# One part of a fused decoder layer on one core: B and C of the state-space stage convolved element by element behind their projection

## The chip, the cores and the metric

The kernel runs on one core of one Trainium2 chip. The metric is the time of one execution on the device in microseconds (us); of several runs the median is given. TensorE (PE) multiplies matrices out of SBUF into PSUM and loads its weights beside that (PEld); VectorE (DVE), ScalarE (ACT) and GpSimd (POOL) work element by element, and SyncE (SP) issues most transfers.

## What is computed

The reference is one decoder layer on x of shape (32, 128, 128), in float32: a state-space mixer, an attention over a second input, and a mixture of eight experts, each followed by a residual and a layer norm. What matters here is the head of the mixer:

```python
zxbcdt = u @ W_in
z, xBC, dt = jnp.split(zxbcdt, (D_INNER, D_INNER + CONV_DIM), axis=-1)
dt = jax.nn.softplus(dt + dt_bias)
xBC = jax.nn.silu(depthwise_conv(xBC, conv_w, conv_b))[:, :l, :]
x, B, C = jnp.split(xBC, (D_INNER, D_INNER + NGROUPS * D_STATE), axis=-1)
```

The depthwise convolution has four taps over time and looks back only: each channel at time s is a weighted sum of the projection at s, s-1, s-2 and s-3, plus a bias. x has 256 channels (two heads of 128), B and C have 64 each. After the scan, `y = (y + D x) * z` is normed by its mean square and multiplied by W_out.

## The kernel before, in words

All 32 sequences of 128 steps are loaded at once as `x_nat`, and each is turned into `xT` (channels on partitions) on TensorE. A short opening prepares weights. Then the state-space stage runs over 16 pairs of sequences; attention and the experts follow, and the change doesn't touch them.

Every engine runs its own list of instructions in its own order, written out by hand, and semaphores with counts tie the lists together. In each list the function `body(n, p, nxt, nxt2, turn)` is the work of a round n, in which the engine finishes pair n and starts pair n+1; `pairs` (line 380) runs two bodies, a loop of six turns with two bodies each, and the last two bodies. p is the parity of n and picks one of two buffers. j = 0, 1 is the sequence within the pair.

The work of a pair, by functions:
- `hi` (line 1024, ScalarE) rounds xT to `xh`, and `lo` (line 1271, VectorE) leaves the rest in `xl`: x as the sum of two reduced parts. Weights are split the same way, so that one product costs three matmuls.
- `front_bc` (line 715, TensorE) gives B and C of both sequences with the convolution inside: the projection weights were multiplied by each tap in advance (`wconv`, line 1251), so four taps with three matmuls each, on x shifted by 0 to 3 steps, and a bias matmul add up in bank 0. `front_x` (line 735) does the same for x, `front_z` (line 726) is a plain projection of six matmuls.
- SiLU is done as half of v(1 + tanh(v/2)): `tanh_bc` (line 1041) and `tanh_x` (line 1051) on ScalarE, `gate_bc` (line 1296) and `gate_x` (line 1305) on VectorE. `xdt_step` (line 1055, ScalarE) multiplies x by its step size.
- `ua_step` (line 571, GpSimd) and `seg` (line 745, TensorE) make the decay between any two steps and the product of B and C; `e_step` (ScalarE) takes the exponential, `w_step` (line 1311, VectorE) multiplies, `skip_step` (line 578, GpSimd) adds D on the diagonal. `yy` (line 759, TensorE) applies the result `w_sb` to `xdt`.
- `y_step` (line 1318, VectorE) multiplies by z, `sq_step` (ScalarE) squares, `sum_heads` (line 588, GpSimd) adds two heads, and `oo` (line 771, TensorE) multiplies by W_out and sums the squares, into columns 0 to 127 and column 128 of bank 7.
- `o_step` (line 1326, VectorE) copies both out of PSUM, `rms_step` (line 593, GpSimd) takes the power -1/2, and in the next round `ln_first` (line 1339, VectorE) makes the residual `xr` and its statistics, `ln_rstd` (line 597, GpSimd) another power, and `ln_norm` (line 1347, VectorE) the normed rows.

The order of VectorE in a round is: w_step 0, gate_bc(n+1), w_step 1, ln_first(n-1), y_step 0, gate_x(n+1, 0), y_step 1, o_step 0, lo(n+2), gate_x(n+1, 1), ln_norm(n-1), o_step 1. In the round n = 14, and in the round 15 behind its first y_step, `split_qk` prepares attention. The order of ScalarE is: e_step 0, tanh_bc(n+1), e_step 1, z_copy(n+1), sq_step 0, tanh_x and xdt_step (n+1, 0), sq_step 1, hi(n+2), tanh_x and xdt_step (n+1, 1). GpSimd: ua_step(n+1, 0), skip_step 0, ua_step(n+1, 1), skip_step 1, sum_heads 0, ln_rstd(n-1), sum_heads 1, rms_step(n). TensorE: seg 0, front_bc(n+1), seg 1, front_z(n+1), yy 0, front_x(n+1, 0), yy 1, oo 0, front_x(n+1, 1), oo 1.

Of the kernel before, what the change touches and what calls it, by code (L numbers as in the profile page):

```python
# [37 lines left out]
PREP = 24  # L38
# [6 lines left out]
def build(nc, t, out):  # L45
# [15 lines left out]
    with ExitStack() as ctx:  # L61
# [72 lines left out]
        cb = sb("cb", [P, CC])  # L134
        cb_part = [sb(f"cb_part{i}", [P, CC], BF16) for i in range(3)]
        cb_rest = sb("cb_rest", [P, CC])
        cb_rows = sb("cb_rows", [P, CC], BF16)
# [30 lines left out]
        pr = [[sb(f"pr{p}{j}", [P, D]) for j in range(2)] for p in range(2)]  # L168
# [30 lines left out]
        cw = sb("cw", [P, TAPS, CC])  # L199
        wconv = sb("wconv", [P, TAPS, CC])  # L200
        xT = sb("xT", [P, NB, S])
        wconv_h = sb("wconv_h", [P, TAPS, CC], F32R)
        wconv_l = sb("wconv_l", [P, TAPS, CC], F32R)
# [61 lines left out]
        s_aprep = sem("act_prep")  # L265
# [7 lines left out]
        t_bc_r, z_ev, t_x_r = sem("t_bc_r"), sem("z_ev"), sem2("t_x_r")  # L273
        bc_gated, x_gated, xdt_r = sem("bc_gated"), sem2("x_gated"), sem2("xdt_r")
# [3 lines left out]
        o_ps, o_ev, sq_added = sem2("o_ps"), sem2("o_ev"), sem2("sq_added")  # L278
# [16 lines left out]
        c3, rw_ld, rw_t = sem("consts3"), sem("rw_loaded"), sem("rw_turned")  # L295
# [215 lines left out]
        def _(pool):  # L511
# [148 lines left out]
        def _(pe):  # L660
# [21 lines left out]
            pe.transpose(bank[5][:, 0:NE], rw_nat[:, :], ident[0:NE, 0:NE]).then_inc(rw_t, 1)  # L682
# [333 lines left out]
        def _(act):  # L1016
# [5 lines left out]
            act.wait_ge(s_w, 16 * 7)  # L1022
            nc.scalar.activation(a_neg[:, :], a_log[:, :], ACT.Exp).then_inc(s_aprep, 1)
# [16 lines left out]

            def tanh_bc(n):
                act.wait_ge(bc_ps, n + 1)
                nc.scalar.activation(t_bc[:, :], bank[0][:, 0:2 * S], ACT.Tanh, scale=0.5).then_inc(t_bc_r, 1)
# [48 lines left out]
            act.wait_ge(rw_t, 1)  # L1092
            nc.scalar.activation(rw_T[:, :], bank[5][:, 0:NE], ACT.Copy).then_inc(s_wTr, 1)
            act.wait_ge(s_dt, 4)
            tanh_bc(0)
# [140 lines left out]
        def _(dve):  # L1236
# [8 lines left out]
            dve.wait_ge(s_w, 16 * 7)  # L1245
# [41 lines left out]
            dve.wait_ge(s_aprep, 1)  # L1287
# [7 lines left out]

            def gate_bc(n, p):
# [29 lines left out]
            def o_step(n, p, j):  # L1326
                dve.wait_ge(o_ps[j], n + 1)
                nc.vector.tensor_copy(pr[p][j][:, :], bank[7][:, 0:D])
                nc.vector.tensor_scalar(ss_eps[p][:, j:j + 1], bank[7][:, D:D + 1], EPS, None, ALU.add).then_inc(o_ev[j], 1)

# [33 lines left out]

            gate_bc(0, 0)
# [3 lines left out]
            def body(n, p, nxt, nxt2, turn):  # L1369
                before_it = not isinstance(n, int) or n  # L1370
                w_step(n, 0)
                if nxt:
                    gate_bc(n + 1, 1 - p)
                w_step(n, 1)
                if before_it:
                    ln_first(n - 1, 1 - p)
# [7 lines left out]
                if nxt2:  # L1384
                    lo(n + 2, p)
# [6 lines left out]
                o_step(n, p, 1)  # L1392
# [244 lines left out]
```

## Time and profile before

| | us |
|---|---|
| median of 3 runs (lowest, highest) | 767.82 (767.24, 767.98) |
| the profiled execution | 767.41 |
| its span, first to last instruction | 765.6 |
| TensorE busy in it, matmuls | 666.7 |
| VectorE busy | 469.3 |
| ScalarE busy | 368.6 |
| GpSimd busy | 289.7 |

The opening lies before 31 us of the span, the state-space stage between there and about 201, then attention and the experts. "Busy" is time within instructions; a matmul's recorded time overlaps the next one's. In the rows below, a timeline line has the start in us, the time in us, engine, line, operation, tile written, tiles read, and in brackets the engine's idle time before it with what ended it.

### The profile page before, as it was taken

To read this page: it belongs to the slowest core of one execution; us is meant where nothing else is said; L and a number is where in the kernel's file an instruction comes from. 1 tells how busy PE (TensorE), PEld (TensorE's weight loads), DVE (VectorE), ACT (ScalarE), POOL (GpSimd) and SP (SyncE) were. 2 spreads that over 40 slices of the span, in tenths; PEclk is the share of its full clock that TensorE was granted. 3 is DMA by queue.
4 is the path that set the end of the run, shared out by engine and by line. 5 is a ranking of instruction groups with operands and counts; after the bars stand their busy time and mean duration, and the time that the engine had idled before them with its cause. 6 is when DMAs were issued, how large, how long until landed. Compare 5 with 4: busy or idle time off the path is not lost.

```text
span 765.6 us, 22082 instructions
## 1 busy us (share of the span) xinstructions
PE 666.7 (87%) x7006; PEld 579.1 (76%) x7070; DVE 469.3 (61%) x1697; ACT 368.6 (48%) x925; POOL 289.7 (38%) x456
## 2 busy tenths in 40 slices
PE   5999999999599999999999998769999999999930
PEld 5998888888477777777777777648888888888820
DVE  3656666666656777777777786564454544444435
ACT  2454444445144544544455445365555554555516
POOL 8455565554200322222332232422333433433433
PEclk9999999999799999999999999689999999999975
DMA  7899996000675445445555440361111111111145
GB/s 199 132 187 181 179 179 120 0 0 14 160 197 130 118 121 136 126 126 132 134 140 132 112 105 16 108 200 40 41 45 45 41 43 47 41 41 48 31 144 203
DMA packets 116617, 80.30 MB, mean 105 GB/s; under 512 B 42072, under 2 KB 105440, under 8 KB 116576
## 3 DMA queue, kind: packets, MB, share of 16 engines
q1 hardware_dynamic: 111072, 68.68, 41.1%
q0 software_dynamic: 4352, 8.99, 4.0%
q10 hardware_dynamic: 1152, 2.10, 0.7%
q8 instruction: 25, 0.41, 0.2%
q14 instruction: 16, 0.13, 0.1%
HBM read 40.06 MB, written 37.57 MB: 101 GB/s over the span
## 4 chain that ended last, share of the span: by engine, by line
PE 67%; DVE 13%; issue 8%; ACT 5%; DMA 3%; SPq 1%; DVEq 1%; ACTq 0%; POOL 0%; POOLq 0%
PE bank L994 13%; PE bank L1010 8%; PE bank L1001 5%; PE bank L848 3%; PE bank L741 3%; PE bank L722 3%; PE bank L849 3%; PE bank L826 3%; PE bank L860 3%; PE bank L844 2%; PE bank L864 2%; DVE xr L1343 2%; PE bank L778 2%; ACT f_o L1229 2%; DVE stats L1334 2%
## 5 line engine op out<-in xcount | busy, mean ns | idle before, releaser
L1147 ACT ACTIVATE pT<-bank 128x512 f32<-128x512 f32 x128 | 76.4, 597 | 70.6 <-PE bank L849 66.6
L1400 DVE TENSOR_REDUCE mx<-bank 128x4 f32<-128x512 f32 x128 | 86.4, 688 | 37.2 <-PE bank L826 20.9
L994 PE MATMUL bank<-w_all,xeh 128*128 x288 | 108.9, 419 | 0.1
L330 POOL TENSOR_TENSOR spare_pool<-minus_half 1x1 f32<-1x1 f32 x88 | 16.1, 183 | 207.5 <-DVE y_out L1572 118.1
L645 POOL DMA_INDIRECT parts<-y_out,part_i x72 | 70.8, 983 | 31.8 <-issue 30.5
L1010 PE MATMUL bank<-w_all,hT 128*128 x576 | 76.3, 275 | 0.9 <-DVE y_out L1572 0.9
L848 PE MATMUL bank<-stack 72*128 72x128 bf16 x512 | 73.7, 221 | 2.2 <-issue 0.2
L849 PE MATMUL bank<-nm_T,sel_max 128*128 128x128 bf16 x512 | 73.6, 221 | 0.0
L1010 PEld LDWEIGHTS bank<-w_all,hT 128*128 128x128 f32 x576 | 70.0, 192 | 1.3 <-issue 1.3
L625 POOL DMA_INDIRECT slots<-row,slot_i x64 | 62.7, 979 | 19.5 <-issue 19.2
L1565 DVE TENSOR_TENSOR hid<-sg,bank 128x512 f32<-128x512 f32 x72 | 49.5, 688 | 29.3 <-ACT sg L1216 26.4
L994 PEld LDWEIGHTS bank<-w_all,xeh 128*128 128x128 f32 x288 | 54.7, 190 | 11.2 <-issue 0.8
L1221 ACT ACTIVATE hT<-bank 128x512 f32<-128x512 f32 x72 | 43.0, 597 | 41.6 <-PE bank L1001 41.6
L849 PEld LDWEIGHTS bank<-nm_T,sel_max 128*128 128x128 bf16 x512 | 50.6, 99 | 15.6 <-issue 0.6
L826 PE MATMUL bank<-stack 72*128 72x128 bf16 x512 | 50.8, 222 | 9.8 <-DVE mx L1400 4.2
L994 PE MATMUL bank<-w_all,xel 128*128 x144 | 56.9, 395 | 0.0
L826 PEld LDWEIGHTS bank<-stack 72*128 72x128 bf16 x512 | 40.4, 99 | 16.2 <-issue 1.4
L1001 PEld LDWEIGHTS bank<-ident,hid 128*128 128x128 f32 x288 | 34.3, 140 | 22.5 <-issue 15.4
L1001 PE MATMUL bank<-ident,hid 128*128 128x128 f32 x288 | 44.0, 275 | 8.2 <-issue 8.2
L848 PEld LDWEIGHTS bank<-stack 72*128 72x128 bf16 x512 | 50.4, 98 | 0.3
L1209 ACT ACTIVATE xeh<-bank 128x128 fp32r<-128x128 f32 x72 | 20.0, 277 | 60.3 <-DVE y_out L1572 58.8
L599 POOL TENSOR_TENSOR v_eps<-mv,eps_pool 128x2 f32<-128x2 f32 x32 | 6.4, 198 | 110.7 <-DVE mv L1337 110.7
(256 smaller groups left out, 1799.2 us busy)
## 6 DMA issues: line engine op xcount, KB each, us to landing
stack<-scr SPq DMA_DIRECT2D x192, 96.0 KB
slots<-pad_rows SPq DMA_DIRECT2D x8, 2145.0 KB, 31.9
xs_in<-slots SPq DMA_DIRECT2D x72, 65.0 KB, 1.8
y_in<-parts SPq DMA_DIRECT2D x16, 256.0 KB, 5.6
scr<-qk_part SPq DMA_DIRECT2D x16, 192.0 KB, 2.3
scr<-qk_part SPq DMA_DIRECT2D x32, 96.0 KB, 2.4
x_nat<-in_x_dram SPq DMA_DIRECT2D x8, 256.0 KB, 4.7
a_in<-x_nat SPq DMA_DIRECT2D x16, 128.0 KB
```

The costliest lines, as they stand in the source:

```text
L625: nc.gpsimd.indirect_dma_start(out=slots, out_offset=bass.IndirectOffsetOnAxis(ap=slot_i[p][:, 2 * j + k:2 * j + k + 1], axis=0), in_=row[ ...
L645: nc.gpsimd.indirect_dma_start(out=parts, out_offset=bass.IndirectOffsetOnAxis(ap=part_i[q][:, 0:1], axis=0), in_=y_out[q][:, :], in_offse ...
L826: last = pe.matmul(b[:, q * P:(q + 1) * P], stack[p][0][:, j, h, :], stack[p][1][:, j, h, :], start=False, stop=(q == HG - 1))
L848: pe.matmul(o, stack[p][1][:, j, h, :], stack[p][0][:, j, h, :], start=False, stop=False)
L849: last = pe.matmul(o, sel_max[:, h, :], nm_T[j][:, :], start=False, stop=(q == HG - 1))
L994: last = pe.matmul(b[:, :], xx[q][:, :], mine[:, w + part, :], start=(z_ == 0), stop=(z_ == 2))
L1001: last = pe.transpose(bank[3][:, c * P:(c + 1) * P], hid[q % 2][:, c * P:(c + 1) * P], ident[:, :])
L1010: last = pe.matmul(bank[4][:, 0:D], hT[q % 2][:, c * P:(c + 1) * P], mine[:, 0, c * P:(c + 1) * P], start=(c == 0), stop=(c == FC - 1))
L1147: nc.scalar.activation(pT[j][:, g, :], bank[4 + g % 2][:, :], ACT.Exp, scale=HD ** -0.5).then_inc(p_r, 1)
L1221: nc.scalar.activation(hT[q % 2][:, :], bank[3][:, :], ACT.Copy).then_inc(m_hT, 1)
L1400: nc.vector.tensor_reduce(mx[j][:, HG * g:HG * g + HG], bank[2 + g % 2][:, :].rearrange("p (h k) -> p h k", h=HG), AX_X, ALU.max).then_inc ...
L1565: nc.vector.tensor_tensor(hid[q % 2][:, :], sg[q % 2][:, :], bank[2][:, :], ALU.mult).then_inc(m_hid, 1)
```

## The change

- B and C are projected without the convolution: front_bc becomes three matmuls with the new split weights `wbc_h` and `wbc_l`, and no bias matmul. The convolution follows on the 128 x 256 result: ScalarE's `last_tap` reads bank 0 and writes `conv_bc` = tap 3 times the projection plus bias, and VectorE's `other_taps` adds the three shifted products, each waiting for the one before. `tanh_bc` and `gate_bc` read `conv_bc` in SBUF instead of bank 0.
- ScalarE rounds x (`hi`) first in a round, not behind the second square.
- The low part of x goes from VectorE (`lo`) to GpSimd, behind the second skip_step, for all pairs but the first two.
- The projection is copied out of bank 7 by ScalarE (`copy_pr`, once for j = 0 behind the second square, once for j = 1 at the round's end) and not by VectorE's `o_step`; the small addition of epsilon goes to GpSimd's `rms_step`, in front of the power.
- VectorE's order becomes: w_step 0, w_step 1, y_step 0, other_taps(n+1), ln_first(n-1), y_step 1, gate_x(n+1, 0), gate_bc(n+1), gate_x(n+1, 1), ln_norm(n-1). In ScalarE's, tanh_bc(n+1) moves behind tanh_x(n+1, 0), and last_tap(n+1) takes its old place.
- In the opening, the tap weights of x alone are multiplied out (256 columns in place of 384), the B and C weights are split, two small strided loads (`tap_bc`, `cb_bc`) are issued on SP's queue behind cb, and one semaphore between ScalarE and VectorE goes.

```diff
+            with nc.allow_non_contiguous_dma(reason="640 numbers, once"):
+                sp.dma_start(tap_bc[:, :], t["L0_attn_conv_w"][:, 0, DI:CC].rearrange("k c -> c k")).then_inc(s_w, 16)
+                sp.dma_start(cb_bc[:, :], t["L0_attn_conv_b"][DI:CC, None]).then_inc(s_w, 16)
...
             def rms_step(n, p):
-                pool.wait_ge(o_ev[1], n + 1)
+                pool.wait_ge(pr_r, 2 * n + 2)
+                nc.gpsimd.tensor_tensor(ss_eps[p][:, :], pr[p][:, :, D], eps_pool[:, :], ALU.add).then_inc(rg_r, 1)
+                pool.wait_ge(rg_r, 2 * n + 1)
...
+                if nxt2:
+                    pool.wait_ge(split_hi, n + 3)
+                    nc.gpsimd.tensor_tensor(xl[p][:, :, TAPS - 1:TAPS - 1 + S], xT[:, bass.ds(n * 2 + 4, 2), :],
+                                            xh[p][:, :, TAPS - 1:TAPS - 1 + S].bitcast(F32), ALU.subtract).then_inc(split_lo, 1)
                 sum_heads(n, 0)
...
-                wait(pe, bc_gated, n)
+                wait(pe, bc_conv, 3 * n)
                 o = bank[0][:, 0:2 * S]
-                pe.matmul(o, cb_rows[:, DI:CC], ones_rows[:, :], start=True, stop=False)
-                for k in range(TAPS):
-                    for wt, xx in ((wconv_h, xh), (wconv_h, xl), (wconv_l, xh)):
-                        last = pe.matmul(o, wt[:, k, DI:CC], xx[p][:, :, k:k + S], start=False,
-                                         stop=(k == TAPS - 1 and wt is wconv_l))
+                for q, (wt, xx) in enumerate(((wbc_h, xh), (wbc_h, xl), (wbc_l, xh))):
+                    last = pe.matmul(o, wt[:, :], xx[p][:, :, TAPS - 1:TAPS - 1 + S], start=(q == 0), stop=(q == 2))
...
-                if j == 0:
-                    wait(pe, o_ev[1], n)
-                else:
-                    pe.wait_ge(o_ev[0], n + 1)
+                wait(pe, pr_r, 2 * n + j)
...
+            def last_tap(n):
+                act.wait_ge(bc_ps, n + 1)
+                wait(act, bc_gated, n)
+                nc.scalar.activation(conv_bc[:, :, :].rearrange("p b s -> p (b s)"), bank[0][:, 0:2 * S], ACT.Identity, bias=cb_bc[:, 0:1],
+                                     scale=tap_bc[:, TAPS - 1:TAPS]).then_inc(bc_tap, 1)
...
+            def copy_pr(n, p, j):
+                act.wait_ge(o_ps[j], n + 1)
+                if not isinstance(n, int) or n >= 2:
+                    act.wait_ge(ln_x, 2 * n - 2)
+                nc.scalar.activation(pr[p][:, j, :], bank[7][:, 0:D + 1], ACT.Copy).then_inc(pr_r, 1)
...
+                if nxt2:
+                    hi(n + 2, p)
                 e_step(n, 0)
                 if nxt:
-                    tanh_bc(n + 1)
+                    last_tap(n + 1)
...
                     tanh_x(n + 1, 0)
+                    tanh_bc(n + 1)
                     xdt_step(n + 1, 1 - p, 0)
                 sq_step(n, 1)
+                copy_pr(n, p, 0)
...
                     tanh_x(n + 1, 1)
                     xdt_step(n + 1, 1 - p, 1)
...
+                copy_pr(n, p, 1)
...
+            def other_taps(n):
+                dve.wait_ge(bc_tap, n + 1)
+                u = bank[0][:, 0:2 * S].rearrange("p (b s) -> p b s", b=2)
+                for q in range(1, TAPS):
+                    if q > 1:
+                        dve.wait_ge(bc_conv, 3 * n + q - 1)
+                    nc.vector.scalar_tensor_tensor(out=conv_bc[:, :, q:S], in0=u[:, :, 0:S - q], scalar=tap_bc[:, TAPS - 1 - q:TAPS - q],
+                                                   in1=conv_bc[:, :, q:S], op0=ALU.mult, op1=ALU.add).then_inc(bc_conv, 1)
...
                 w_step(n, 0)
-                if nxt:
-                    gate_bc(n + 1, 1 - p)
                 w_step(n, 1)
-                if before_it:
-                    ln_first(n - 1, 1 - p)
                 y_step(n, p, 0)
                 if not nxt:
                     split_qk(1, 1)
                 if nxt:
+                    other_taps(n + 1)
+                if before_it:
+                    ln_first(n - 1, 1 - p)
+                y_step(n, p, 1)
+                if nxt:
                     gate_x(n + 1, 0)
-                y_step(n, p, 1)
-                o_step(n, p, 0)
-                if nxt2:
-                    lo(n + 2, p)
+                    gate_bc(n + 1, 1 - p)
                 if nxt:
                     gate_x(n + 1, 1)
                 if before_it:
                     ln_norm(n - 1, 1 - p, 0)
                 if nxt and not nxt2:
                     split_qk(0, 0)
-                o_step(n, p, 1)
```

## Rows read from the trace of the kernel before

**Rows 1.** The span and the mean granted clock.
```profile
core 0: 765.6 us, clock 0.960
```

**Rows 2.** Windows: length, busy us (PE, PEld, DVE, ACT, POOL), granted clock, DMA.
```profile
96.00:106.00 10.00, 9.24 (x78) 8.79 (x77) 6.66 (x23) 4.68 (x14) 5.93 (x9) 1.00 1.25 178
...
191.00:196.00 5.00, 2.28 (x17) 2.01 (x17) 4.89 (x16) 1.28 (x5) 2.92 (x6) 1.00 0.56 146
...
201.00:206.00 5.00, 2.98 (x17) 1.88 (x18) 3.28 (x8) 0.00 (x0) 0.00 (x0) 0.50 0.59 130
```

**Rows 3.** The chain of waits, 92 to 114 us: start, time, what.
```profile
101.26 0.36 DVE y_sb L1323
...
105.95 1.46 PE bank L722 x12
...
111.31 0.36 DVE y_sb L1323
```

**Rows 4.** Groups of instructions, 92 to 182 us: busy us, mean ns | idle before, releaser.
```profile
L1343 DVE SCALAR_TENSOR_TENSOR xr<-pr,r_gate,x_nat 128x128 f32<-128x128 f32 x18 | 13.7, 798 | 0.0
...
L767 PE MATMUL bank<-w_sb,xdt 128*128 128x128 f32 x72 | 12.5, 297 | 7.7 <-DVE y_sb L1323 7.0
...
L591 POOL TENSOR_TENSOR sq_sum<-sq_sb 128x128 f32<-128x128 f32 x18 | 8.2, 456 | 19.7 <-ACT sq_sb L1073 19.7
```

**Rows 5.** The timeline of the opening, SyncE's queue and TensorE.
```profile
3.80 0.47 SPq L401 DMA_DIRECT2D nscale<-n_L_attn_norm_scale_dram  x1
...
6.33 6.25 SPq L405 DMA_DIRECT2D x_nat<-in_x_dram  x6
...
12.56 0.71 PEld L668 LDWEIGHTS bank<-ident,x_nat 128*128 128x128 f32 x4 [2.97 <-DMA x_nat<-in_x_dram]
```

**Rows 6.** The timeline of the first pair.
```profile
32.00 0.28 ACT L1091 ACTIVATE wq_T<-bank 128x128 f32<-128x128 f32 x1
...
39.22 0.73 POOL L580 TENSOR_TENSOR w_sb<-w_sb,d_diag 128x256 f32<-128x256 f32 x1 [0.72 <-DVE w_sb L1314]
...
40.76 0.42 DVE L1323 TENSOR_TENSOR y_sb<-z_sb,bank 128x256 f32<-128x256 f32 x1
```

**Rows 7.** The timeline of one round in the loop.
```profile
92.33 0.42 DVE L1308 SCALAR_TENSOR_TENSOR x_s<-t_x,bank 128x256 f32<-128x256 f32 x1 [0.76 <-ACT t_x L1053]
...
92.66 0.41 DVE L1323 TENSOR_TENSOR y_sb<-z_sb,bank 128x256 f32<-128x256 f32 x1
...
92.89 0.70 ACT L1060 ACTIVATE xdt<-x_s,dt_half 128x128 f32<-128x128 f32 x2 [0.59 <-DVE x_s L1308]
...
93.49 0.40 ACT L1073 ACTIVATE sq_sb<-y_sb 128x256 f32<-128x256 f32 x1
...
93.80 0.40 ACT L1027 ACTIVATE xh<-xT 128x256 fp32r x1
...
94.57 0.38 ACT L1053 ACTIVATE t_x<-bank 128x256 f32<-128x256 f32 x1 [0.37 <-PE bank L741]
...
94.99 0.42 DVE L1308 SCALAR_TENSOR_TENSOR x_s<-t_x,bank 128x256 f32<-128x256 f32 x1 [0.21 <-ACT t_x L1053]
...
96.27 0.71 POOL L595 TENSOR_TENSOR r_gate<-ss_eps,minus_half 128x2 f32<-128x2 f32 x1 [1.84 <-DVE ss_eps L1329]
...
96.95 1.04 POOL L575 TENSOR_TENSOR ua<-upto,dt_parts 128x512 fp32r<-128x512 f32 x1
...
97.95 0.73 POOL L580 TENSOR_TENSOR w_sb<-w_sb,d_diag 128x256 f32<-128x256 f32 x1
...
102.55 0.19 POOL L599 TENSOR_TENSOR v_eps<-mv,eps_pool 128x2 f32<-128x2 f32 x1
...
102.82 0.71 POOL L601 TENSOR_TENSOR r_ln<-v_eps,minus_half 128x2 f32<-128x2 f32 x1
```

**Rows 8.** The timeline of the stage's end, VectorE.
```profile
192.60 0.42 DVE L1323 TENSOR_TENSOR y_sb<-z_sb,bank 128x256 f32<-128x256 f32 x1
...
197.97 0.61 DVE L1343 SCALAR_TENSOR_TENSOR xr<-pr,r_gate,x_nat 128x128 f32<-128x128 f32 x2 [0.82 <-POOL r_gate L595]
...
199.12 0.15 DVE L1337 BATCH_NORM_AGGREGATE mv<-stats 128x2 f32<-128x6 f32 x1
```

More of the change, by code:

```diff
@@ L37 @@
 POOL1 = 18
-PREP = 24
+PREP = 26
 C2N = 9
@@ L133, in build @@
         wz_l = sb("wz_l", [P, DI], F32R)
[L134 to L137, printed above, removed]
+        cb = sb("cb", [P, DI])
+        cb_part = [sb(f"cb_part{i}", [P, DI], BF16) for i in range(3)]
+        cb_rest = sb("cb_rest", [P, DI])
+        cb_rows = sb("cb_rows", [P, DI], BF16)
+        wbc_h = sb("wbc_h", [P, 2 * NS], F32R)
+        wbc_l = sb("wbc_l", [P, 2 * NS], F32R)
+        tap_bc = sb("tap_bc", [P, TAPS])
+        cb_bc = sb("cb_bc", [P, 1])
+        conv_bc = sb("conv_bc", [P, 2, S])
         w_out = sb("w_out", [P, NH, D])
@@ L166, in build @@
         sq_sum = [sb(f"sq_sum{j}", [P, S]) for j in range(2)]
-        pr = [[sb(f"pr{p}{j}", [P, D]) for j in range(2)] for p in range(2)]
+        pr = [sb(f"pr{p}", [P, 2, D + 1]) for p in range(2)]
         ss_eps = [sb(f"ss_eps{p}", [P, 2]) for p in range(2)]
@@ L198, in build @@
         own.append(first)
-        cw = sb("cw", [P, TAPS, CC])
-        wconv = sb("wconv", [P, TAPS, CC])
+        cw = sb("cw", [P, TAPS, DI])
+        wconv = sb("wconv", [P, TAPS, DI])
         xT = sb("xT", [P, NB, S])
-        wconv_h = sb("wconv_h", [P, TAPS, CC], F32R)
-        wconv_l = sb("wconv_l", [P, TAPS, CC], F32R)
+        wconv_h = sb("wconv_h", [P, TAPS, DI], F32R)
+        wconv_l = sb("wconv_l", [P, TAPS, DI], F32R)
         first.close()
@@ L273, in build @@
         t_bc_r, z_ev, t_x_r = sem("t_bc_r"), sem("z_ev"), sem2("t_x_r")
+        pr_r = sem("projection_copied")
+        bc_tap, bc_conv = sem("bc_first_tap"), sem("bc_convolved")
         bc_gated, x_gated, xdt_r = sem("bc_gated"), sem2("x_gated"), sem2("xdt_r")
@@ L1021, in _ @@
                                      ACT.Copy).then_inc(s_xT, 1)
-            act.wait_ge(s_w, 16 * 7)
-            nc.scalar.activation(a_neg[:, :], a_log[:, :], ACT.Exp).then_inc(s_aprep, 1)
+            act.wait_ge(s_w, 16 * 9)
+            nc.scalar.activation(a_neg[:, :], a_log[:, :], ACT.Exp)
             def hi(n, p):
@@ L1039, in _ @@
             nc.scalar.preload_act_table_set("exp_and_others")
+            def last_tap(n):
[3 more added lines that the diff above has]
+                                     scale=tap_bc[:, TAPS - 1:TAPS]).then_inc(bc_tap, 1)
             def tanh_bc(n):
-                act.wait_ge(bc_ps, n + 1)
-                nc.scalar.activation(t_bc[:, :], bank[0][:, 0:2 * S], ACT.Tanh, scale=0.5).then_inc(t_bc_r, 1)
+                act.wait_ge(bc_conv, 3 * n + 3)
+                nc.scalar.activation(t_bc[:, :], conv_bc[:, :, :].rearrange("p b s -> p (b s)"), ACT.Tanh, scale=0.5).then_inc(t_bc_r, 1)
             def z_copy(n, p):
@@ L1091, in _ @@
                 nc.scalar.activation(dst, src, ACT.Copy).then_inc(s_wTr, 1)
-            act.wait_ge(rw_t, 1)
+            act.wait_ge(s_wT, 5)
             nc.scalar.activation(rw_T[:, :], bank[5][:, 0:NE], ACT.Copy).then_inc(s_wTr, 1)
             act.wait_ge(s_dt, 4)
+            last_tap(0)
             tanh_bc(0)
@@ L1301, in gate_bc @@
                     last = nc.vector.scalar_tensor_tensor(out=dst, in0=t_bc[half:half + NS, :], scalar=1.0,
-                                                          in1=bank[0][half:half + NS, 0:2 * S], op0=ALU.add, op1=ALU.mult)
+                                                          in1=conv_bc[half:half + NS, :, :].rearrange("p b s -> p (b s)"),
+                                                          op0=ALU.add, op1=ALU.mult)
                 last.then_inc(bc_gated, 1)
@@ L1324, in y_step @@
                                         bank[6][:, 0:NH * S].rearrange("p (h s) -> p h s", h=NH), ALU.mult).then_inc(y_r[j], 1)
[L1326 to L1329, printed above, removed]
             def ln_stats(n, p, base):
@@ L1339, in ln_first @@
             def ln_first(n, p):
-                dve.wait_ge(rg_r, n + 1)
+                dve.wait_ge(rg_r, 2 * n + 2)
                 for j in range(2):
-                    nc.vector.scalar_tensor_tensor(out=xr[p][j][:, None, :], in0=pr[p][j][:, None, :], scalar=r_gate[p][:, j:j + 1],
+                    nc.vector.scalar_tensor_tensor(out=xr[p][j][:, None, :], in0=pr[p][:, j:j + 1, 0:D], scalar=r_gate[p][:, j:j + 1],
                                                    in1=x_nat[:, bass.ds(n * 2 + j, 1), :], op0=ALU.mult, op1=ALU.add).then_inc(ln_x, 1)
@@ L1363, in split_qk @@
                 nc.vector.tensor_tensor(part[2], rest, part[1], ALU.subtract).then_inc(q_st, 1)
+            other_taps(0)
             gate_bc(0, 0)
```

21 lines of the change are left out of this document (9 added, 12 removed).

## The prediction, made before the changed kernel was run

> **What bounds the kernel now.** The profiled execution took 767.41 us, 1.8 more than its span of 765.6 [rows 1]; it lies 0.4 (0.05%) under the median of the runs, 767.82, and the sum is made against it. First I looked where the diff works: only in the opening and in the sixteen rounds of the state-space stage. The windows [rows 2] show that stage at full granted clock, TensorE busy for 9.24 of 10 us and no other engine over 6.7. The chain of waits [rows 3] puts one y_step 10.05 after the other, and between them stand both PE and DVE: TensorE issues about 9 us of matmuls per round and then stops for y_step(n, 0). The groups [rows 4] say why: 7.7 us of idle time ahead of the yy matmuls, 7.0 of it on y_sb. That y_step stands behind ln_first, whose two xr instructions take 798 ns each, though alone the pair is through in 0.61 [rows 8]: they have two SBUF inputs and run beside GpSimd. So the round is a close race, and what decides is the order of each engine's instructions. The timeline [rows 5 to 8] gives the durations.
>
> **The change, part by part.**
>
> *TensorE.* front_bc falls from 13 matmuls to 3; twelve take 1.46 [rows 3], so ten give 1.2 us per round, if nothing else ends later.
>
> *The ring that the new order closes.* I follow the diff's order from the copy of a projection to the next one. Each step is the start of one row to the start of its successor.
> 1. copy_pr(n, 1) on ScalarE: 0.28, the 128x128 copy out of PSUM [rows 6]; GpSimd wakes 0.08 later (v_eps ends at 102.74, r_ln starts at 102.82 [rows 7]): 0.36.
> 2. rms_step's new add has v_eps's shape: 0.19 + 0.08 = 0.27.
> 3. r_gate to the next ua: 0.68. 4. ua to skip_step: 1.00 [rows 7].
> 5. skip_step to y_step(n, 0), through the yy matmuls: 39.22 to 40.76, 1.54 [rows 6].
> 6. y_step to the first tap: 0.33 (x_s to y_sb [rows 7]).
> 7. Three taps. They have w_sb's kind of operands, one in PSUM, and x_s's size: 0.42. Each waits for the one before; no row of the loop shows VectorE waiting for itself, so I take 0.04, as from t_x to x_s [rows 7]. 0.46 + 0.46 + 0.33 = 1.25.
> 8. ln_first(n-1) now stands here. GpSimd has by then ua, skip_step, the moved low part and the sum of squares in a row, and the sum has just begun: 0.2 of waiting for it (bounds 0, and a whole sum, 0.46 [rows 4]).
> 9. ln_first alone: 197.97 to 199.12, and 0.08 for the last aggregate: 1.23 [rows 8].
> 10. y_step(n, 1): 0.33. 11. gate_x(n+1, 0) to xdt: 0.56. 12. xdt to square: 0.60. 13. square to copy_pr(n, 0): 0.31 [rows 7].
> 14. copy_pr(n, 0) to tanh_x(n+1, 1): 0.19, the copy's 0.28 less the overlap of 0.09 that the square shows.
> 15. tanh_x to gate_x(n+1, 1): 0.42. 16. gate_x to xdt: 0.56. 17. xdt to copy_pr(n, 1): 0.60.
>
> The sum is 10.43 for a round that takes 10.05 now. Nothing in it is TensorE's but the yy matmuls: the 1.2 us freed fall into a wait. In the same laying out TensorE finishes front_z about 1.7 us before w_sb is ready, and stands again ahead of oo(n, 1), which now needs copy_pr(n, 0). The copies stand on ScalarE behind both xdt steps, GpSimd's rms_step behind the copies, and ua(n+1, 0) and skip_step(n, 0) behind rms_step.
>
> *What costs nothing in a round, and its cover.* Rounding x first in the round (0.31) delays e_step(n, 0), but skip_step(n, 0) waits a full ua longer, about 1.0; without that cover it would cost 0.31. The first tap on ScalarE, at most 0.6, delays w_step(n, 1), which has about 1.9 until y_step. The low part on GpSimd (skip_step's shape, 0.73) delays the sum by less than yy(n, 1) takes to arrive. gate_bc, now with two SBUF inputs, may wait for GpSimd's 0.71 power; it lies between y_step and gate_x(n+1, 1), which waits some 0.5 longer for its tanh. o_step's removal from VectorE (about 0.9 with the low part 0.43) is what the taps refill.
>
> *Opening.* Two more loads on SP's queue stand ahead of the x loads of group 2, 0.47 each by nscale's issue; TensorE stood still for that load (PEld 2.97) and runs without a break afterwards [rows 5]: +0.9. Bounds: 0, as cw and cb carry a third less, and 1.9. VectorE's preparation shrinks and gains two splits, hidden behind TensorE's transposes. The first B and C path then has 0.6 + 3 x 0.46 + tanh and two gates before gate_x(0, 0); ScalarE's xdt(0, 1) and the third rounding come after it, ahead of e_step(0, 0). Laid out from the end of the weight copies, at 32.9, the first y_step comes at 41.55 in place of 40.76 [rows 6]: +0.8.
>
> *Sum.* From y_step(0, 0) to y_step(15, 0) it is now 40.76 to 192.60 [rows 6, 8], 151.8. Then: 15 x 10.43 = 156.4; less 0.9 in the first round, which has no ln_first (1.43, of which about 0.5 goes to waiting for TensorE's front_x); plus 1.0 in the last but one, whose copies for attention stand ahead of copy_pr(14, 1): 156.5. That is +4.7. Behind y_step(15, 0), ln_first(14) now stands ahead of y_step(15, 1), its 1.23 in full, and the extra add 0.27 comes again: +1.5. With 0.9 + 0.8 for the opening: +7.9, and attention starts on this chain. 767.4 + 7.9 = 775.3.
>
> *Bounds of the unknown.* High: taps 0.06 dearer each for a scalar from SBUF, a whole sum waited for: 10.87, +6.6: 782. Low: no wait at the port, taps at 0.33 + 0.04, no later opening: about 10.0, 768.
>
> **The port rule.** The low part goes from VectorE to GpSimd, and gate_bc becomes an instruction with two SBUF inputs. The rows show xr waiting beside ua (1.04) and skip_step (0.73): 798 ns on the mean in place of about 300, half an instruction each [rows 4, 7, 8]. By the Trainium skill, "SBUF — State Buffer", section "SBUF: two separate sides", whichever of the two starts first holds the shared pair for its whole instruction and the other fully blocks. I keep the 0.2; the strict rule makes a rival.
>
> **Rivals.**
> - *TensorE stays the bound (faster).* y_step(n, 0) loses ln_first ahead of it, the wait of 7.0 us in the groups goes, and the ring, if shorter than I lay it, does not close: the round is 10.05 - 1.2 = 8.85, the sum 767.4 - 15 x 1.2 + 1.7, about 751. For it: TensorE's 9.24 of 10. Against: seventeen steps, fifteen with a row. It decides from a ring under 10.0, so about 0.4 of the steps would have to be missing. 0.18 for all that lies under 766.
> - *No change.* The same ring at its low bounds, 10.0, with the opening hidden: about 768. 0.10.
> - *A whole instruction at the port.* xr waits for a whole sum, and gate_bc for a whole power: step 8 is 0.46, the ring 10.69, +3.9: 779. 0.08. This is what the Trainium skill's page says, and no row yet bears it out to the end.
> - *TensorE's clock falls.* It would idle about 2.7 us of 10.4. With 2.28 of 5 us busy the granted clock was still 1.00 between 191 and 196, and 0.50 (1.2 GHz) between 201 and 206, behind a longer stretch of little work [rows 2]. At half clock its 7.8 us of issue become 15.6 per round: 15 x 5.2 = +78, 845. 0.04, as the rows show much idler stretches at full clock.
>
> **How the numbers follow.** The forecast, slower by the ring: 0.60, its own range 768 to 782. Slower in all: 0.60 + 0.08 + 0.04 = 0.72. A measurement of this kernel can tell about 0.2%, 1.5 us, from no change: same 0.10, faster 0.18. The range of 766 to 782 reaches below the low bound of the sum and leaves out the rest of the faster case (about 0.14) and the clock (0.04).
>
> **What would show it.** Right: y_sb instructions of j = 0 stand 10.4 apart; ua starts as r_gate ends and r_gate's operands come from the copy; TensorE waits for w_sb over 1 us ahead of yy(n, 0) and for the copy ahead of oo(n, 1); xr stands directly behind the third tap; ScalarE's square waits behind xdt. Wrong: y_sb under 10.0 apart with TensorE unbroken from seg to oo; or taps that take well over 0.5; or a granted clock under 1.00 in the stage.

## The result and the profile after

The changed kernel takes 777.09 us (median of 4 runs, 774.35 to 777.87) against 767.53 for the kernel before on the same chip: ratio 1.0119, 95% interval 1.01 to 1.0139. It is 1.2% slower; 775.3 was forecast, in a range of 766 to 782.

The profiled execution is the fastest of the four, 774.35, 2.7 (0.35%) under the median. The first reduction of attention (mx) starts at 200.87 before and at 210.04 after: +9.17, and the medians differ by +9.56. That the profiled execution shows less (774.35 against 767.41, +6.9) is decided behind the stage, for the most part where attention hands over to the experts: between 450 and 500 us the windows give it a granted clock of 0.99 and the kernel before 0.86. So in what follows the stage is read by the start of mx and by y_step to y_step, and whole kernels by their medians.

One round of the kernel before by windows, from y_step to y_step; the columns are those of [rows 2]:

```profile
101.24:111.31 10.07, 9.15 (x75) 8.69 (x75) 6.84 (x24) 4.71 (x13) 5.94 (x9) 1.00 1.19 183
```

And of the changed kernel, one round in the middle of the stage and the last-but-one pair's round:

```profile
102.31:112.68 10.37, 7.95 (x67) 7.50 (x66) 6.20 (x21) 5.37 (x16) 6.76 (x12) 1.00 1.25 183
...
185.24:199.96 14.72, 11.87 (x80) 10.89 (x78) 7.86 (x24) 7.16 (x19) 5.72 (x10) 0.88 0.10 22
```

TensorE is busy for 7.95 us in place of 9.15: it has lost its 1.2 us, and the round, 10.05 on the mean before, became 0.32 longer. No engine is busy for nearly the whole round any more. The groups of the changed kernel between 92 and 182 us say what each waits for (busy, mean ns | idle before, releaser).

```profile
L1358 DVE TENSOR_TENSOR y_sb<-z_sb,bank 128x256 f32<-128x256 f32 x18 | 7.6, 421 | 15.6 <-PE bank L778 15.6
...
L1373 DVE SCALAR_TENSOR_TENSOR xr<-pr,r_gate,x_nat 128x128 f32<-128x128 f32 x18 | 5.9, 368 | 0.0
...
L1335 DVE SCALAR_TENSOR_TENSOR b_sb<-t_bc,conv_bc 64x256 f32<-64x256 f32 x9 | 3.7, 410 | 0.0
...
L603 POOL TENSOR_TENSOR ss_eps<-pr,eps_pool 128x2 f32<-128x2 f32 x9 | 1.7, 191 | 12.9 <-ACT pr L1120 12.9
...
L1074 ACT ACTIVATE xdt<-x_s,dt_half 128x128 f32<-128x128 f32 x36 | 12.5, 394 | 20.1 <-DVE x_s L1343 20.1
...
L786 PE MATMUL bank<-w_out,y_sb 128*128 128x128 f32 x72 | 11.9, 288 | 9.8 <-ACT pr L1120 9.8
L778 PE MATMUL bank<-w_sb,xdt 128*128 128x128 f32 x68 | 11.1, 286 | 9.7 <-POOL w_sb L588 9.7
```

Read as a circle: TensorE (L778) waits for GpSimd's w_sb, GpSimd (L603) for ScalarE's copy pr, ScalarE (L1074) for VectorE's x_s, VectorE (L1358) for TensorE. Before, TensorE's wait ahead of yy was for y_sb [rows 4]; that wait is gone and xr fell from 798 to 368 ns, but where 7.7 us of idle time stood ahead of yy, 9.7 now stand there and 9.8 ahead of oo (L786). The timeline of one round shows the circle step by step, first VectorE's part, then ScalarE's, then GpSimd's and the next y_step:

```profile
102.31 0.42 DVE L1358 TENSOR_TENSOR y_sb<-z_sb,bank 128x256 f32<-128x256 f32 x1 [1.64 <-PE bank L778]
102.64 1.50 DVE L1327 SCALAR_TENSOR_TENSOR conv_bc<-bank,tap_bc,conv_bc 128x254 f32<-128x254 f32 x3
104.06 0.67 DVE L1373 SCALAR_TENSOR_TENSOR xr<-pr,r_gate,x_nat 128x128 f32<-128x128 f32 x2
...
105.34 0.42 DVE L1358 TENSOR_TENSOR y_sb<-z_sb,bank 128x256 f32<-128x256 f32 x1
105.68 0.41 DVE L1343 SCALAR_TENSOR_TENSOR x_s<-t_x,bank 128x256 f32<-128x256 f32 x1
...
106.24 0.69 ACT L1074 ACTIVATE xdt<-x_s,dt_half 128x128 f32<-128x128 f32 x2 [1.64 <-DVE x_s L1343]
106.84 0.40 ACT L1087 ACTIVATE sq_sb<-y_sb 128x256 f32<-128x256 f32 x1
107.15 0.25 ACT L1120 ACTIVATE pr<-bank 128x129 f32<-128x129 f32 x1
107.31 0.37 ACT L1067 ACTIVATE t_x<-bank 128x256 f32<-128x256 f32 x1
...
107.71 0.42 DVE L1343 SCALAR_TENSOR_TENSOR x_s<-t_x,bank 128x256 f32<-128x256 f32 x1 [0.85 <-ACT t_x L1067]
...
108.27 0.69 ACT L1074 ACTIVATE xdt<-x_s,dt_half 128x128 f32<-128x128 f32 x2 [0.60 <-DVE x_s L1343]
108.87 0.26 ACT L1120 ACTIVATE pr<-bank 128x129 f32<-128x129 f32 x1
...
109.21 0.19 POOL L603 TENSOR_TENSOR ss_eps<-pr,eps_pool 128x2 f32<-128x2 f32 x1 [1.43 <-ACT pr L1120]
109.47 0.71 POOL L605 TENSOR_TENSOR r_gate<-ss_eps,minus_half 128x2 f32<-128x2 f32 x1
110.15 1.04 POOL L583 TENSOR_TENSOR ua<-upto,dt_parts 128x512 fp32r<-128x512 f32 x1
111.15 0.72 POOL L588 TENSOR_TENSOR w_sb<-w_sb,d_diag 128x256 f32<-128x256 f32 x1
...
112.68 0.42 DVE L1358 TENSOR_TENSOR y_sb<-z_sb,bank 128x256 f32<-128x256 f32 x1 [1.79 <-PE bank L778]
```

Start to start these are 0.33, 1.42, 1.28, 0.34, 0.56, 0.60, 0.31, 0.16, 0.40, 0.56, 0.60, 0.34, 0.26, 0.68, 1.00, 1.53: 10.37, the round.

Where the 9.17 us came from: the first y_step 41.33 in place of 40.76, +0.57; the first round 9.39 for 10.24, -0.85; thirteen rounds 134.52 for 130.55, +3.97; the last but one 14.72 for 11.05, **+3.67**; behind it +1.8. The 14.72 was not foreseen in that size. TensorE's timeline there (L752 is front_x):

```profile
189.88 0.63 PE L710 MATMUL bank<-ident,a_in 128*128 128x128 f32 x4 [2.69 <-DVE c_sb L1335]
190.35 0.61 PE L786 MATMUL bank<-w_out,y_sb 128*128 128x128 f32 x4
...
191.29 0.28 PE L752 MATMUL bank<-wconv_l,xh 128*128 128x256 f32 x1
191.41 0.38 PE L752 MATMUL bank<-wconv_h,xh 128*128 128x256 f32 x1
191.58 0.42 PE L752 MATMUL bank<-wconv_h,xl 128*128 128x256 f32 x1
191.80 0.42 PE L752 MATMUL bank<-wconv_l,xh 128*128 128x256 f32 x1
...
193.29 1.05 PE L719 MATMUL bank<-a_T,wq_T 128*128 128x256 f32 x2
```

front_tr(0, 0) (L710), the first transpose of attention, waits for the last gate_bc, which the change put behind gate_x on VectorE. oo(14, 0) and front_x(15, 1) are queued behind it. After this stop of 2.69 us the matmuls come 0.21 apart in place of 0.12: the granted clock is at the lower of its levels, 1.2 GHz (0.50 between 192 and 194 us).

### The profile page after: what moved, and what is told of

Same layout as the page of the kernel before. It is cut to its first block, busy times and chain, and to the rows that moved or that the text cites. A ratio compares the mean times of both kernels' runs of the same rounds, so it can differ in the third digit from the quotient of the medians.

```text
span 772.6 us, 21962 instructions
## 1 busy us (share of the span) xinstructions
PE 656.5 (85%) x6909; PEld 561.3 (73%) x6910; DVE 462.9 (60%) x1669; ACT 380.3 (49%) x973; POOL 301.3 (39%) x486
## 4 chain that ended last, share of the span: by engine, by line
PE 59%; DVE 13%; issue 11%; ACT 7%; POOL 4%; DMA 3%; SPq 1%; DVEq 1%; ACTq 1%; POOLq 0%
PE bank L1002 13%; PE bank L1018 8%; PE bank L1009 5%; PE bank L857 3%; PE bank L856 3%; PE bank L852 3%; PE bank L831 3%; PE bank L868 3%; PE bank L834 3%; PE bank L872 2%; DVE conv_bc L1327 2%; PE bank L719 2%; ACT f_o L1253 2%; PE bank L778 2%; DVE stats L1364 2%
## 5 line engine op out<-in xcount | busy, mean ns | idle before, releaser
L831 PE MATMUL bank<-mask_q,ident_bf 128*128 128x512 bf16 x128 | 50.4, 394 | 7.8 <-DVE mx L1428 4.6
```

Of the source, the lines that this page charges most:

```text
L831: pe.matmul(b[:, :], ident_bf[:, :], mask_q[:, :, :], start=True, stop=False)
```

## The experiments

The theory is the prediction's ring: the order of the copies, powers and taps on three engines closes a circle, and TensorE is not in it but for yy. The rivals: TensorE still sets the round; contention between VectorE and GpSimd does; VectorE's or GpSimd's sum of work does. "Round" below is y_step to y_step in the middle of the stage; mx is the start of attention's first reduction in the profiled run. e1 to e4, e5 to e8 and e9 with e10 were each run on one chip beside runs of the kernel before, whose medians were 767.41, 767.03 and 766.54; they differ by 1 us, so a difference between kernels of two groups is uncertain by that much, beside the spread of their runs.

| kernel | median us | ratio to before (95%) | round | mx |
|---|---|---|---|---|
| before | 767.53 | 1 | 10.05 | 200.87 |
| the change | 777.09 | 1.0119 (1.01 to 1.0139) | 10.37 | 210.04 |
| e1 ten idle matmuls | 778.98 | 1.0148 (1.0122 to 1.0174) | 10.38 | 212.00 |
| e2 transpose waits for taps | 774.89 | 1.0093 (1.0076 to 1.011) | 10.37 | 207.32 |
| e3 taps first | 769.11 | 1.0014 (0.9996 to 1.0032) | 9.74 | 201.41 |
| e4 copies first | 764.38 | 0.9961 (0.9945 to 0.9976) | 9.22 | 194.14 |
| e5 skip first | 772.36 | 1.0066 (1.0047 to 1.0086) | 9.88 | 205.12 |
| e6 copies on VectorE | 769.94 | 1.0048 (1.0026 to 1.007) | 9.92 | 202.86 |
| e7 low part on VectorE | 779.90 | 1.0174 (1.0128 to 1.0219) | 10.65 | 214.57 |
| e8 all orders | 744.23 | 0.9709 (0.9668 to 0.975) | 8.10 | 176.16 |
| e9 convolution alone | 786.48 | 1.0248 (1.0223 to 1.0273) | 11.15 | 222.98 |
| e10 all orders, ten idle matmuls | 754.41 | 0.9836 (0.9815 to 0.9856) | 8.93 | 189.65 |

**e1: is TensorE in the ring?**

```diff
                 o = bank[0][:, 0:2 * S]
+                for k in range(10):
+                    pe.matmul(o, wbc_h[:, :], xh[p][:, :, TAPS - 1:TAPS - 1 + S], start=True, stop=True)
```

> Gives front_bc ten more matmuls whose result the following three overwrite, so TensorE issues per round what it issued before the change (ten at 0.12 us). Ring theory (the round of 10.36 us is closed by the copies, GpSimd's powers and VectorE's taps, and TensorE waits in it): the round stays at 10.36 and the time is that of the change plus at most 1.5 us for the first pair's own front_bc, 776 to 779. Rival, TensorE still sets a part of the round: each round longer by up to 1.2, 16 x 1.2 = +19, about 796.

Measured: round 10.38, median +1.9 us, of which 1.26 is the first y_step (42.59 for 41.33). The groups of e1 show where the ten matmuls went; the idle time ahead of yy fell from 9.7 to 0.9 and nothing came later:

```profile
L788 PE MATMUL bank<-w_out,y_sb 128*128 128x128 f32 x72 | 11.9, 288 | 9.8 <-ACT pr L1122 9.8
L780 PE MATMUL bank<-w_sb,xdt 128*128 128x128 f32 x72 | 11.9, 287 | 0.9 <-POOL w_sb L588 0.9
```

TensorE does not set this round. In the order of the change, the ten matmuls saved are worth nothing in a round; ahead of the first y_step they are worth 1.26 us.

**e2: the long last round.**

```diff
                 if isinstance(n, int) and n == 0:
-                    pe.wait_ge(bc_gated, NPAIR)
+                    pe.wait_ge(bc_conv, 3 * NPAIR)
```

> The first transpose of attention, front_tr(0, 0), waits for the last tap of pair 15 (the last reader of bank 0) instead of for gate_bc(15), which no longer reads bank 0. Theory: the last-but-one round is 14.72 us long instead of about 11.4 because TensorE stands 2.69 us at that wait with oo(14, 0) and front_x(15, 1) queued behind it, and then runs at half clock: 2 to 3.7 us less than the change, 773.4 to 775. Rival, the long last round comes from the copies for attention on ScalarE (copy_aT, first_part, copy_v ahead of copy_pr(14, 1)): within 0.5 us of the change, 776.6 to 777.6.

Measured: the last-but-one round is 11.47 in place of 14.72, the granted clock in it 1.00 in place of 0.88, the median 2.2 us under the change. So most of the +3.67 is this wait, which nothing needs any longer (gate_bc no longer reads the bank that the transpose overwrites), with the lower clock that followed it. The copies for attention on ScalarE, which I had in mind, stand in e2's trace for 0.87 us between the last xdt_step and copy_pr(14, 1) (192.28 to 193.15), and the round is 11.47 with them, 11.4 by the forecast.

**e3: the taps where VectorE stands idle.**

```diff
                 w_step(n, 1)
+                if nxt:
+                    other_taps(n + 1)
                 y_step(n, p, 0)
...
-                if nxt:
-                    other_taps(n + 1)
                 if before_it:
                     ln_first(n - 1, 1 - p)
```

> VectorE runs other_taps(n+1) ahead of y_step(n, 0), where it stands idle 1.8 us, instead of behind it. Ring theory: the ring loses the three taps (1.3 to 1.5 us with the step into them) until the next chain closes at about 9.9 us: 15 x 0.4 to 0.6 less, 767 to 771. Rival, the taps cost the same wherever they stand, since VectorE's sum of work or the contention with GpSimd sets the round: within 2 us of the change, 775 to 779. Rival, w_step is late behind the taps and y_step waits for them: slower than the change.

Measured: round 9.74, 8.0 us under the change. The same instructions cost 0.63 us less per round in the other place; VectorE's sum of work is not the bound.

**e4: the copies ahead of the xdt steps.**

```diff
                     tanh_bc(n + 1)
-                    xdt_step(n + 1, 1 - p, 0)
                 sq_step(n, 1)
                 copy_pr(n, p, 0)
+                if nxt:
+                    xdt_step(n + 1, 1 - p, 0)
...
                     tanh_x(n + 1, 1)
+                copy_pr(n, p, 1)
+                if nxt:
                     xdt_step(n + 1, 1 - p, 1)
...
-                copy_pr(n, p, 1)
```

> ScalarE copies the projection ahead of the xdt steps: copy_pr(n, 0) ahead of xdt_step(n+1, 0), copy_pr(n, 1) ahead of xdt_step(n+1, 1). Ring theory: the ring loses xdt (0.60) twice and the waits of xdt for gate_x (0.56) twice, and the next chain closes at about 9.0 to 9.3 us: 15 x 1.1 to 1.4 less, 756 to 761, faster than the kernel before. Rival, the bound is the port shared by VectorE and GpSimd or TensorE's own order: at most 5 us less than the change, 772 to 777.

Measured: round 9.22, inside the 9.0 to 9.3 expected; the total of 764.38 is 12.7 under the change and misses the 756 to 761. The trace of the stage accounts for more (mx 15.9 earlier); the last-but-one round stayed at 14.87, and the ten runs of e4 lie between 759.73 and 766.29, the profiled one being the fastest. Where the others lose their time isn't shown. The largest single step is ScalarE's order: the copy stood behind work for the next pair that waits for VectorE.

**e5: skip_step ahead of ua_step.**

```diff
-                for j in range(2):
-                    if nxt:
-                        ua_step(n + 1, j)
-                    skip_step(n, j)
+                skip_step(n, 0)
+                if nxt:
+                    ua_step(n + 1, 0)
+                skip_step(n, 1)
+                if nxt:
+                    ua_step(n + 1, 1)
```

> GpSimd does skip_step(n, 0) ahead of ua_step(n+1, 0), and skip_step(n, 1) ahead of ua_step(n+1, 1). Ring theory: the ring passes from r_gate straight to skip_step and loses one ua (1.00 us) until the chains that ua then heads (it is needed by seg of the next round) close at about 10.0: 15 x 0.35 less than the change, 770 to 774. Rival, contention: as ua and skip_step still run for the same time beside VectorE, the round stays at 10.36 and the time within 2 us of the change.

Measured: round 9.88, 4.7 us less. The ua was on the ring; contention with it is not what the round was made of.

**e6 and e7: two moves of the change undone.** In e6 VectorE copies the projection, in one instruction, and ScalarE's two copies are taken out:

```diff
+            def copy_pr(n, p, j):
+                dve.wait_ge(o_ps[j], n + 1)
+                nc.vector.tensor_copy(pr[p][:, j, :], bank[7][:, 0:D + 1]).then_inc(pr_r, 1)
...
                     gate_bc(n + 1, 1 - p)
+                copy_pr(n, p, 0)
...
                     split_qk(0, 0)
+                copy_pr(n, p, 1)
```

> Undoes one part: VectorE copies the projection again (129 columns, the sum of squares with it; epsilon stays with GpSimd), copy 0 behind gate_bc(n+1), copy 1 at its round's end; all else as in the change. Ring theory: the copies no longer stand behind ScalarE's two xdt steps, and the round falls to 9.9 to 10.1: 769 to 773. Rival, VectorE was relieved by the move and becomes the longer list again: round of 10.4 or more, 777 to 783.

In e7 the low part of x is VectorE's again, and GpSimd's instruction for it is taken out:

```diff
                 y_step(n, p, 1)
+                if nxt2:
+                    lo(n + 2, p)
                 if nxt:
                     gate_x(n + 1, 0)
```

> Undoes another part: VectorE makes the low part of x again, behind y_step(n, 1), and GpSimd is relieved of 0.7 us a round; all else as in the change. Ring theory: the low part on VectorE lies on the ring (between y_step 1 and gate_x 0, about 0.34) while GpSimd's place was not on it: round of 10.6 to 10.8, 780 to 784, so that the move itself was a gain. Rival, GpSimd's extra 0.7 us is what made the change slower: round of 9.7 to 10.1, 768 to 773.

Measured: e6 has a round of 9.92 and is 7.2 us faster than the change, e7 a round of 10.65 and is 2.8 us slower (its mx is 4.5 later). The two point in opposite directions. Taking the low part from VectorE was a gain, since GpSimd's place for it is beside the ring; giving the copies to ScalarE, where they were put, was a loss, though it relieves VectorE.

**e8: all steps of the change in another order**, e2, e3 and e4 with GpSimd's list rewritten and the rounding behind z_copy:

```diff
-                for j in range(2):
-                    if nxt:
-                        ua_step(n + 1, j)
-                    skip_step(n, j)
+                skip_step(n, 0)
+                if nxt:
+                    ua_step(n + 1, 0)
+                skip_step(n, 1)
+                sum_heads(n, 0)
+                if nxt:
+                    ua_step(n + 1, 1)
+                sum_heads(n, 1)
                 if nxt2:
                     pool.wait_ge(split_hi, n + 3)
...
-                sum_heads(n, 0)
                 if not isinstance(n, int) or n:
                     ln_rstd(n - 1, 1 - p, 0)
-                sum_heads(n, 1)
                 rms_step(n, p)
```

> The change with all its steps in another order: taps ahead of y_step(n, 0); copies ahead of the xdt steps; front_tr(0, 0) waits for the taps; the rounding of x behind z_copy(n+1); on GpSimd skip 0, ua 0, skip 1, sum 0, ua 1, sum 1, low part, ln_rstd, rms_step. Ring theory: the round falls to 8.2 to 8.6 us, close to the 7.8 us of matmuls that TensorE issues, and the stage ends 27 to 34 us ahead of the change: 743 to 750, 2 to 3% faster than the kernel before. Rival, the two rings that e3 and e4 opened share a third one near 9.2 (GpSimd's five steps, or the port): 758 to 763.

Measured: 744.23 us, 2.9% faster than the kernel before and 4.2% faster than the change, with a round of 8.10. One round of e8 by windows, GpSimd's groups between 70 and 150 us, and TensorE's one stop in a round:

```profile
97.51:105.61 8.10, 7.67 (x67) 7.43 (x67) 6.35 (x21) 5.52 (x16) 6.96 (x12) 1.00 1.27 185
```

```profile
L583 POOL TENSOR_TENSOR ua<-upto,dt_parts 128x512 fp32r<-128x512 f32 x20 | 20.8, 1040 | 0.0
L588 POOL TENSOR_TENSOR w_sb<-w_sb,d_diag 128x256 f32<-128x256 f32 x20 | 14.7, 734 | 3.7 <-DVE w_sb L1353 3.7
...
L624 POOL TENSOR_TENSOR xl<-xT,xh 128x256 fp32r<-128x256 f32 x10 | 9.1, 915 | 0.0
```

```profile
104.41 0.71 PE L780 MATMUL bank<-w_sb,xdt 128*128 128x128 f32 x4 [0.43 <-POOL w_sb L588]
```

TensorE, busy for 7.67 of 8.10 us, still waits for GpSimd's w_sb, but only for 0.43 us in the round: the next limit is near.

**e9: the convolution alone, in the order of the kernel before.** Rounding, low part and copies stand in their old places and on their old engines, the copy in one instruction and the addition of epsilon still on GpSimd; in VectorE's list:

```diff
                 w_step(n, 0)
+                if nxt:
+                    other_taps(n + 1)
                 w_step(n, 1)
+                if nxt:
+                    gate_bc(n + 1, 1 - p)
+                if before_it:
+                    ln_first(n - 1, 1 - p)
                 y_step(n, p, 0)
...
```

> The convolution alone in the order of the kernel before: TensorE's three matmuls, last_tap where tanh_bc stood, other_taps behind w_step(n, 0), gate_bc behind w_step(n, 1), tanh_bc behind e_step 1; rounding, low part and copies stand in their old places on their old engines (the copy in one instruction of 129 columns, epsilon on GpSimd). Ring theory: on VectorE three taps (1.3 us) and a gate now stand ahead of ln_first and y_step(n, 0), more than the 1.2 us that TensorE gives up: round of 10.5 to 11.0, 775 to 784, so that the moves that came with the change repaid a part. Rival, the freed matmuls do count here and it is the moves that cost: round of 9.0 to 9.9, 751 to 765.

Measured: 786.48 us, beyond the upper end expected, with a round of 11.15 and four of 12.0 to 12.4. So the moves that came with the change repaid some 9 us of what the convolution by itself costs in the old order. Three things in the trace lie beyond what was expected. First gate_bc; VectorE's and GpSimd's timelines in one round, and gate_bc's group between 76 and 190 us:

```profile
107.42 1.15 DVE L1329 SCALAR_TENSOR_TENSOR b_sb<-t_bc,conv_bc 64x256 f32<-64x256 f32 x1 [0.15 <-ACT t_bc L1053]
108.59 0.86 DVE L1329 SCALAR_TENSOR_TENSOR c_sb<-t_bc,conv_bc 64x256 f32<-64x256 f32 x1
...
107.25 1.05 POOL L583 TENSOR_TENSOR ua<-upto,dt_parts 128x512 fp32r<-128x512 f32 x1
108.25 0.92 POOL L588 TENSOR_TENSOR w_sb<-w_sb,d_diag 128x256 f32<-128x256 f32 x1
```

```profile
L1329 DVE SCALAR_TENSOR_TENSOR b_sb<-t_bc,conv_bc 64x256 f32<-64x256 f32 x10 | 10.5, 1048 | 1.6 <-ACT t_bc L1053 1.6
L1329 DVE SCALAR_TENSOR_TENSOR c_sb<-t_bc,conv_bc 64x256 f32<-64x256 f32 x10 | 8.7, 869 | 0.1
```

In the changed kernel b_sb takes 410 ns; here, where ua and skip_step run beside them, the two take 1.92 us. Second the clock: in the four rounds of over 12 us it was granted at 0.86, and they are together 4.2 us longer than four of 11.15. Third, the first y_step comes at 43.02, 1.7 later than in the change; why isn't shown.

```profile
75.96:87.14 11.18, 8.05 (x65) 7.63 (x65) 8.37 (x25) 4.98 (x14) 6.24 (x10) 1.00 1.22 201
87.14:99.53 12.39, 9.49 (x65) 9.07 (x65) 8.29 (x25) 5.16 (x14) 6.24 (x10) 0.86 1.12 198
```

**e10: the order of e8 with e1's ten idle matmuls.**

> The order of e8 with ten overwritten matmuls more in front_bc (1.2 us of TensorE a round, as in e1). In e8 the round is 8.10 and GpSimd's list has hardly a gap, TensorE's issues take about 7.8. If TensorE is now close behind, the round becomes 9.0 to 9.3: +14 to +18 us against e8, 758 to 762, and the convolution that gave nothing in the order of the change is worth 2% in this one. Rival, GpSimd alone sets the round of e8 and TensorE waits as in e1: within 3 us of e8, 743 to 748.

Measured: round 8.93, 754.41 us, 10.2 above e8. The round is just below the band and the total below the 758, as 0.83 of the 1.2 us is paid. Now TensorE is busy almost without a break:

```profile
97.00:105.94 8.94, 8.85 (x78) 8.64 (x77) 6.32 (x22) 5.64 (x16) 7.02 (x11) 1.00 1.07 190
```

In this order the saved matmuls are worth 10 us, where in the order of the change they were worth 1.9. Ahead of the first y_step alone it is 2.29 here (43.32 for 41.03) and 1.26 there.

## Why the prediction was right, and which terms were off

*The ring* is shown. Every one of its steps stands in the timeline with the row that was taken for it; forecast 10.43, measured 10.37. e1 shows that TensorE is not in it, e3, e4 and e5 each take one stretch out (taps, xdt, ua) and the round falls to the next chain, and e6 reopens it from ScalarE's side. Two of its terms were off and cancelled. Step 7 was too short: the taps take 0.48 each with about 0.03 of waiting for the one before, where 0.42 and 0.04 were taken, so from the first tap to xr it is 1.42 for 1.25. Step 8, the wait for GpSimd's sum, was too long: the xr pair takes 0.67 beside 0.61 alone [rows 8], a wait of 0.06 where 0.2 was taken, so steps 8 and 9 are 1.28 for 1.43. Steps 7 to 9 together: 2.70 for 2.68. By the rows the two errors belong together: GpSimd's skip_step, low part and sum start at 102.46, 103.16 and 103.86, one directly behind the other, so the sum ends when GpSimd's list lets it, and longer taps use up the wait for it.

*The last-but-one round* is the term that failed: +1.0 was put down, for copies of attention on ScalarE. They are there, and e2 without the wait has 11.47, the forecast's 11.4. Missed was a queue: gate_bc moved back in VectorE's list, and I asked only whether gate_x(n+1, 1) is held up behind it, not who else waits for it: front_tr(0, 0) waits for the last gate_bc, with oo(14, 0) behind it. It cost 3.25 us (14.72 against 11.47), partly through the clock.

*The opening*, +1.7 forecast, was +0.57. TensorE's wait for the x loads of group 2 ended at 12.85 for 12.56, +0.3 in place of 0.9: the issue of those loads moved from 6.33 to 7.69, but it then took 5.11 us in place of 6.25, so most of the shift was absorbed. Nor did the 0.3 reach the first pair. TensorE was taken for the limit of the opening, but dt_v, with which the chain to ScalarE's weight copies begins, stood at the end of VectorE's list without a wait; now VectorE is done earlier and waits for TensorE. The kernel before, then the changed one:

```profile
29.61 0.22 DVE L1280 TENSOR_TENSOR dt_v<-bank,dt_bias 128x64 f32<-128x64 f32 x1
...
29.48 0.22 DVE L1306 TENSOR_TENSOR dt_v<-bank,dt_bias 128x64 f32<-128x64 f32 x1 [0.34 <-PE bank L670]
```

So this chain starts 0.13 earlier instead of 0.9 later. The rest of the start is as laid out: from last_tap(0) at 32.58 to the first y_step 8.75 us, forecast 8.65 from the end of the weight copies at 32.9.

*First round and tail:* 9.39, forecast 9.5; +1.8, forecast +1.5.

Together: 7.9 - 0.1 (first round) - 1.1 (thirteen rounds) + 3.3 - 1.1 + 0.3 = 9.2, the 9.17 measured. That the total came so close is in part luck: the missed wait stands against the opening and the rounds.

*The rivals.* TensorE as the bound fell (e1), but only by the order: in e10, where it is busy for 8.85 of 8.94 us, it is that. No change fell. The clock in the round fell: with 7.95 of 10.37 busy it stayed at 1.00 in the thirteen rounds. The whole instruction at the port fell by its price, 0.26 more in step 8. The rows: xr beside ua and skip_step before, then, in the changed kernel, the first xr beside the sum and gate_bc beside the power r_ln.

```profile
99.14 1.44 DVE L1343 SCALAR_TENSOR_TENSOR xr<-pr,r_gate,x_nat 128x128 f32<-128x128 f32 x2
99.64 0.79 POOL L580 TENSOR_TENSOR w_sb<-w_sb,d_diag 128x256 f32<-128x256 f32 x1
...
103.86 0.46 POOL L599 TENSOR_TENSOR sq_sum<-sq_sb 128x128 f32<-128x128 f32 x1
104.06 0.40 DVE L1373 SCALAR_TENSOR_TENSOR xr<-pr,r_gate,x_nat 128x128 f32<-128x128 f32 x1
...
105.76 0.71 POOL L611 TENSOR_TENSOR r_ln<-v_eps,minus_half 128x2 f32<-128x2 f32 x1
106.01 0.41 DVE L1335 SCALAR_TENSOR_TENSOR b_sb<-t_bc,conv_bc 64x256 f32<-64x256 f32 x1
```

The second xr before ends 0.15 after GpSimd's skip_step (100.58 and 100.43), and in the changed kernel the first xr ends 0.15 after the sum (104.46 and 104.32), in every round. So xr does wait for the sum to end; it costs little because 0.20 of the sum's 0.46 have passed when xr starts, and most of the rest is covered by the 0.35 that one xr takes anyway. b_sb takes its 0.41, the most of it within r_ln's 0.71, and is not held up. By the Trainium skill, "SBUF — State Buffer", section "SBUF: two separate sides", the engine that comes second waits for the other's whole instruction. xr agrees with that in both kernels, and so does e9: b_sb, begun 0.17 into a ua, ends 0.27 after it. For the power on 128 x 2 numbers the rows of the changed kernel do not agree: no wait is seen in its 0.71 us.

Not tried: the opening with the two small loads behind the x loads, whose 0.3 us is below what the medians can tell.

## What to carry to other kernels

When work is taken from the busiest engine, first lay out the circle through the in-order queues that closes without it; the round is the longest such circle, or the busiest engine's own work where that is longer (e10), and e8 against the change (8.10 and 10.37 with the same instructions) shows what order alone is worth. In each list put what other engines wait for (a copy, a skip) ahead of what only prepares the next round. And when an instruction moves back in its list, look up every wait on its semaphore, the ones in the last rounds and of other phases too: one of them may no longer need it.

## What was not expected of the hardware

- A VectorE instruction with two SBUF inputs that starts while GpSimd's ua, skip_step, low part or sum runs never ended sooner than a fixed time after that one: xr on 128x128 0.15 us (it takes 0.35 alone), b_sb and c_sb on 64x256 0.28 us (in the changed kernel 0.41 and 0.42; in e9 1.15 and 0.86). The other way round, GpSimd's skip_step in e9 and low part in e8, both on 128x256, end 0.60 us after the VectorE instruction that they met, and take 0.92 us in place of 0.73 and 0.74. GpSimd's power on 128x2 does not hold up a b_sb that starts 0.25 into it, but is itself held up in e7, where it starts 0.09 into VectorE's low part and takes 0.90 us in place of 0.71.
- The granted clock: with two stops of 1.33 and 1.09 us a round, as in the changed kernel, it stays at 1.00. After the stop of 2.69 us in its last-but-one round it fell to 0.50 for about 3.4 us; in e9, with stops of 1.46 and 1.68 us and a round of 11.15, it did so in four of the rounds and not in the others.
- The same kernel's total differs by up to 7 us between runs (e3: 764.22 to 771.51), while within a profiled run the rounds in the middle of the stage repeat to 0.01 us (the change). In which stage the runs differ isn't shown, as one run of each kernel was profiled. In the profiled runs of before and after most of the difference that the stage doesn't explain lies where attention hands over to the experts, with the granted clock there.
